# Four states' drive products move from VectorE to TensorE in a selective scan, and the join behind it is laid out anew

### Which function is being tuned?

```python
def step(h, inp):
    dt_t, B_t, C_t, u_t = inp
    dA = jnp.exp(dt_t[..., None] * A)
    h = dA * h + (dt_t * u_t)[..., None] * B_t[:, None, :]
    y = jnp.einsum('bds,bs->bd', h, C_t)
    return (h, y)
_, ys = jax.lax.scan(step, h0, (T(dt), T(Bm), T(Cm), T(u)))
y = jnp.swapaxes(ys, 0, 1) + D_param * u
y = y * _silu(z)
mamba_out = jnp.einsum('ble,de->bld', y, out_proj_w)
...
out1 = _layernorm(x + mamba_out, ln1_g, ln1_b)
h = jax.nn.relu(jnp.einsum('bld,fd->blf', out1, ffn_w1) + ffn_b1)
f = jnp.einsum('blf,df->bld', h, ffn_w2) + ffn_b2
return _layernorm(out1 + f, ln2_g, ln2_b)
```

### What does the change do?

Scan: the drives of states 7, 10, 12 and 15 are made on TensorE. dt u of a pair is transposed in eight blocks into two banks (shared with the projection), ScalarE keeps them in SBUF, lays B of the four states out as diagonal 124 x 124 tiles from columns fetched element by element, and TensorE multiplies the blocks with the diagonals into the shared banks, where VectorE's scan reads them; their decays go to SBUF tiles. The shared banks are handed from state to state a half at a time. GpSimd makes the drives of 5, 9 and 13. The skip term is written into the sum's banks by ScalarE, and the gate is one product for both halves. The B rows of the four states are no longer broadcast.

Join: four buffers deep instead of two, in the order below; the roots on ScalarE and the reciprocals on VectorE in place of GpSimd's powers; the residual goes through TensorE, turned, with its gain and shift applied by ScalarE; the first layer takes 496 columns at a time. The rest of the join's code is cut here. In the tokenizer, the scan and the join, transfers of 124 rows are split into 112 and 12.

```diff
+    def act_root(self, act, s, k):
+        n = self.rows
+        act.wait_ge(self.var_ready, k)
+        act.activation(self.veps[s][0:n, :], self.var[s][0:n, :], ACT.Sqrt, bias=self.minus_half[0:n, 0:1],
+                       scale=self.gain / D).then_inc(self.veps_ready, 1)
+    def dve_rstd(self, dve, s, k):
+        n = self.rows
+        dve.wait_ge(self.veps_ready, k)
+        dve.reciprocal(self.rstd[s][0:n, :], self.veps[s][0:n, :]).then_inc(self.rstd_ready, 1)
...
+EVEN_ROWS = HALF // 16 * 16
+PIECES = (slice(0, EVEN_ROWS), slice(EVEN_ROWS, HALF))
+MOVED = 16 * len(PIECES)
+def move_rows(eng, out, source, done, **how):
+    for rows in PIECES:
+        eng.dma_start(out[rows], source[rows], **how).then_inc(done, 16)
...
-    POOL_DRIVES = (5, 10, 15)
+    POOL_DRIVES = (5, 9, 13)
+    PE_DRIVES = (7, 10, 12, 15)
+    BLOCKS = PAIR // HALF
     LEAD = 4
     EARLY = 3
-    DVE_DRIVES = [n for n in range(STATES) if n not in POOL_DRIVES]
-    NDVE, NPOOL = len(DVE_DRIVES), len(POOL_DRIVES)
+    DVE_DRIVES = [n for n in range(STATES) if n not in POOL_DRIVES + PE_DRIVES]
+    NDVE, NPOOL, NPE = len(DVE_DRIVES), len(POOL_DRIVES), len(PE_DRIVES)
     LAST = DVE_DRIVES[-1]
+    BEHIND = {1: 7, 4: 10, 6: 12, 8: 15}
+    LAID_BEHIND = {0: 0, 1: 1, 7: 2, 10: 3}
...
                 def project(t, s):
-                    pe.wait_ge(out_kept, number(t, s))
+                    if not is_job(t, s, PAIRS - 1):
+                        pe.wait_ge(turned_kept, (number(t, s) + 2) * KH)
+                    pe.sem_inc(seen, 1)
...
                     last.then_inc(out_done, 1)
...
+                def turn(t, s, k):
+                    pe.wait_ge(dtu_ready, number(t, s) + 1)
+                    if not is_job(t, s, 0):
+                        pe.wait_ge(scanned, ((number(t, s) - 1) * STATES + PE_DRIVES[-1]) * KH + KH + k + 1)
+                    for q in range(BLOCKS):
+                        last = pe.transpose(shared_ps[0:HALF, k, q * P:(q + 1) * P],
+                                            dtu[s][:, k, q * HALF:(q + 1) * HALF], ident[:, :])
+                    last.then_inc(turned, 1)
+                def make_drive(t, s, n):
+                    j = PE_DRIVES.index(n)
+                    pe.wait_ge(laid, (number(t, s) * NPE + j + 1) * BLOCKS)
+                    if j == 0:
+                        pe.wait_ge(turned_kept, (number(t, s) + 1) * KH)
+                        pe.wait_ge(out_kept, number(t, s))
+                    pe.sem_inc(seen, 1)
+                    for k in halves:
+                        if j:
+                            pe.wait_ge(scanned, (number(t, s) * STATES + PE_DRIVES[j - 1]) * KH + KH + k + 1)
+                            pe.sem_inc(seen, 1)
+                        for q in range(BLOCKS):
+                            last = pe.matmul(shared_ps[:, k, q * HALF:(q + 1) * HALF], dtuT[0:HALF, k, q, :],
+                                             diag[j][0:HALF, q, :], start=True, stop=True)
+                        last.then_inc(pe_driven, 1)
                 def pair(t, s):
                     if not is_job(t, s, 0):
-                        pe.wait_ge(gated_ready, number(t, s) * KH)
-                    pe.wait_ge(ins_in[s], t * 16 + 16)
-                    for k in halves:
-                        pe.matmul(y_ps[k][:, 0:PAIR], d_diag[k][:, :], ins[s][:, U, k, :], start=True, stop=False)
-                    if not is_job(t, s, 0):
+                        pe.wait_ge(gated_ready, number(t, s))
                         project(*job_before(t, s))
+                    pe.wait_ge(y_ready, (number(t, s) + 1) * KH)
                     for n in range(STATES):
                         add_up(t, s, n)
+                        if n in BEHIND:
+                            make_drive(t, s, BEHIND[n])
+                    if not is_job(t, s, PAIRS - 1):
+                        for k in halves:
+                            turn(*job_after(t, s), k)
+                for k in halves:
+                    turn(0, 0, k)
...
                 def feed(t, s, n):
-                    count = number(t, s) * STATES + n
+                    if n in PE_DRIVES:
+                        j = PE_DRIVES.index(n)
+                        before = number(t, s) * STATES + PE_DRIVES[j - 1] - (STATES if j == 0 else 0)
+                        if j == 0 and is_job(t, s, 0):
+                            before = -1
+                    else:
+                        before = number(t, s) * STATES + n - (2 if n - 1 in PE_DRIVES else 1)
                     for k in halves:
                         dt = ins[s][:, DT, k, :].rearrange("p (b t) -> p b t", b=2)
-                        act.wait_ge(scanned, count * KH + k - KH + 1 + KH)
-                        act.activation(decay[k][:, :, 1:L], dt[:, :, 1:L], ACT.Exp,
+                        act.wait_ge(scanned, (before + 1) * KH + k + 1)
+                        act.activation((kept_decay if n in PE_DRIVES else decay)[k][:, :, 1:L], dt[:, :, 1:L], ACT.Exp,
                                        scale=a_neg[:, k, n:n + 1]).then_inc(decay_ready, 1)
+                def keep_turned(t, s, k):
+                    act.wait_ge(turned, number(t, s) * KH + k + 1)
+                    act.activation(dtuT[0:HALF, k, :, :], shared_ps[0:HALF, k, :].rearrange("t (q c) -> t q c", q=BLOCKS),
+                                   ACT.Copy).then_inc(turned_kept, 1)
+                def lay(t, s, j):
+                    act.wait_ge(bT_in[s], (t + 1) * MOVED * NPE)
+                    if not is_job(t, s, 0):
+                        act.wait_ge(pe_driven, ((number(t, s) - 1) * NPE + j + 1) * KH)
+                    for q in range(BLOCKS):
+                        act.activation(diag[j][0:HALF, q, :], ident[0:HALF, 0:HALF], ACT.Copy,
+                                       scale=bT[s][0:HALF, j, q:q + 1]).then_inc(laid, 1)
+                def start_sum(t, s):
+                    act.wait_ge(ins_in[s], t * 16 + 16)
+                    if not is_job(t, s, 0):
+                        act.wait_ge(gated_ready, number(t, s))
+                    for k in halves:
+                        act.activation(y_ps[:, k, 0:PAIR], ins[s][:, U, k, :], ACT.Copy,
+                                       scale=d_par[:, k:k + 1]).then_inc(y_ready, 1)
...
-                        if n == LAST and not is_job(t, s, PAIRS - 1):
+                        if n == LAST - 1 and not is_job(t, s, PAIRS - 1):
                             keep_dtu(*job_after(t, s))
-                        if n == EARLY + 3 and not is_job(t, s, 0):
+                        if n in LAID_BEHIND:
+                            lay(t, s, LAID_BEHIND[n])
+                        if n == EARLY and not is_job(t, s, 0):
+                            for k in halves:
+                                keep_turned(t, s, k)
+                            start_sum(t, s)
+                        if n == EARLY + 2 and not is_job(t, s, 0):
                             keep_out(*job_before(t, s))
                 keep_dtu(0, 0)
+                for k in halves:
+                    keep_turned(0, 0, k)
+                start_sum(0, 0)
...
+                    elif n in PE_DRIVES:
+                        source = shared_ps
                     else:
                         dve.wait_ge(driven, number(t, s) * NDVE + DVE_DRIVES.index(n) + 1)
                         source = drive[n % DEPTH]
...
                         dve.wait_ge(parted, count - DEPTH + 1)
                     for k in halves:
                         dve.wait_ge(decay_ready, count * KH + k + 1)
-                        dve.tensor_tensor_scan(state[n % DEPTH][:, k, :], decay_ps[k][:, 0:PAIR], source[:, k, :], 0.0,
+                        if n in PE_DRIVES:
+                            dve.wait_ge(pe_driven, (number(t, s) * NPE + PE_DRIVES.index(n)) * KH + k + 1)
+                        factor = decay_sb[k] if n in PE_DRIVES else decay_ps[k]
+                        dve.tensor_tensor_scan(state[n % DEPTH][:, k, :], factor[:, 0:PAIR], source[:, k, 0:PAIR], 0.0,
                                                ALU.mult, ALU.add).then_inc(scanned, 1)
                 def gate(t, s):
                     dve.wait_ge(summed, (number(t, s) + 1) * STATES)
                     dve.wait_ge(out_done, number(t, s))
-                    for k in halves:
-                        dve.tensor_tensor(gated[k][:, :], ins[s][:, SZ, k, :], y_ps[k][:, 0:PAIR],
-                                          ALU.mult).then_inc(gated_ready, 1)
+                    dve.tensor_tensor(gated[:, :, :], ins[s][:, SZ, :, :], y_ps[:, :, 0:PAIR],
+                                      ALU.mult).then_inc(gated_ready, 1)
...
-        AT_ONCE = 2
+        AT_ONCE, DEEP = 2, 4
...
+                def first_layer(t, s):
+                    pe.wait_ge(o1T_ready, job(t, s) + 1)
+                    wait_job(pe, hid_ready, t, s, 1, per=UNITS)
+                    pe.sem_inc(seen, 1)
+                    for k in halves:
```

(124 more changed lines are left out.)

232 lines of the change are left out of this document (95 added, 137 removed).

### What did one profiled run look like?

How to read it: one execution, slowest core, us unless ns; L and a number is a source line. 1 busy time by engine, 2 the same in 40 slices (tenths; PEclk the granted TensorE clock), 3 DMA queues, 4 the chain that set the end, 5 groups by cost and what they waited for, 6 DMA issues and landing times. The chain is left out here.

```text
span 3965.5 us, 62288 instructions
## 1 busy us (share of the span) xinstructions
PE 3148.5 (79%) x17010; PEld 1801.2 (45%) x17010; DVE 2933.7 (74%) x4105; ACT 1679.5 (42%) x3130; POOL 2246.8 (57%) x1359
## 2 busy tenths in 40 slices
PE   8969966677777777777777585699898995799999
PEld 4545532233233233333233475466576775455555
DVE  2459969999999999999999577444454337455655
ACT  2247754444444444444444233344343333334443
POOL 2237769888888988998998575222211003122222
PEclk9979979999999998998998776799998995899999
DMA  2224455555555555555554222010100111333332
GB/s 84 70 100 173 179 198 188 194 197 197 195 195 191 199 196 190 200 197 188 201 196 163 62 82 63 23 26 24 30 26 19 35 35 49 83 73 74 74 73 56
DMA packets 203459, 475.61 MB, mean 120 GB/s; under 512 B 52232, under 2 KB 119160, under 8 KB 195192
## 3 DMA queue, kind: packets, MB, share of 16 engines
q1 hardware_dynamic: 203384, 474.69, 36.8%
HBM read 390.79 MB, written 79.74 MB: 119 GB/s over the span
## 5 line engine op out<-in xcount | busy, mean ns | idle before, releaser
L1006 POOL TENSOR_TENSOR scan.part<-scan.state,scan.bc 128x992 f32<-128x992 f32 x512 | 1158.4, 2287 | 167.4 <-DVE scan.state L954 91.9
L840 PE MATMUL scan.y_ps<-scan.part,keep.ident 128*128 128x496 f32 x2048 | 963.9, 607 | 273.2 <-POOL scan.part L1006 273.1
L893 ACT ACTIVATE scan.decay_ps<-scan.ins,scan.a_neg 128x494 f32<-128x494 f32 x1024 | 689.9, 676 | 870.0 <-DVE scan.state L954 870.0
L954 DVE TENSOR_TENSOR_SCAN scan.state<-scan.decay_ps,scan.drive 128x496 f32<-128x496 f32 x832 | 929.7, 1166 | 0.0
L840 PEld LDWEIGHTS scan.y_ps<-scan.part,keep.ident 128*128 128x128 f32 x2048 | 369.2, 194 | 845.8 <-POOL scan.part L1006 533.1
L937 DVE TENSOR_TENSOR scan.drive<-scan.dtu_ps,scan.bc 128x992 f32<-128x992 f32 x416 | 483.6, 1163 | 7.2 <-ACT scan.dtu_ps L885 7.2
L2449 POOL TENSOR_TENSOR moe2.accT<-moe2.accT,moe2.wy 128x256 f32<-128x256 f32 x217 | 157.2, 724 | 443.5 <-DVE moe2.wy L2416 443.5
L2405 DVE TENSOR_SCALAR moe2.hid<-moe2.hid_ps,moe2.b 128x256 f32<-128x256 f32 x496 | 217.2, 480 | 190.1 <-PE moe2.hid_ps L2322 190.1
L2373 ACT ACTIVATE moe2.hid<-moe2.hid_ps,moe2.b 128x256 f32<-128x256 f32 x496 | 207.8, 470 | 342.5 <-PE moe2.hid_ps L2322 342.5
L2322 PE MATMUL moe2.hid_ps<-moe2.now,moe2.w 64*128 64x256 f32 x1984 | 283.8, 405 | 6.6 <-ACT moe2.now L2386 6.6
L863 PE MATMUL scan.y_ps<-scan.ins,scan.d_diag 128*128 128x496 f32 x128 | 115.7, 1058 | 215.1 <-DVE scan.gated L961 190.8
(11 more groups left out here) (276 smaller groups left out, 5028.2 us busy)
## 6 DMA issues: line engine op xcount, KB each, us to landing
scan.bc<-rates SPq DMA_DIRECT2D x512, 496.0 KB, 4.2
scan.ins<-spill SPq DMA_DIRECT2D x32, 1488.0 KB, 8.0
spill<-min.kept SPq DMA_DIRECT2D x32, 992.0 KB
moe2.gates<-spread SPq DMA_DIRECT2D x62, 512.0 KB, 6.2
spill<-min.steps SPq DMA_DIRECT2D x32, 496.0 KB, 2.7
tok.xt<-xT SPq DMA_DIRECT2D x16, 512.0 KB, 9.6
tokens<-tok.h SPq DMA_DIRECT2D x16, 248.0 KB
tokens<-tok.xn SPq DMA_DIRECT2D x16, 248.0 KB
```

The costliest lines, as they stand in the source:

```text
L840: last = pe.matmul(y_ps[k][:, 0:PAIR], ident[:, :], part[n % DEPTH][:, k, :], start=False, stop=(n == STATES - 1))
L893: act.activation(decay[k][:, :, 1:L], dt[:, :, 1:L], ACT.Exp, scale=a_neg[:, k, n:n + 1]).then_inc(decay_ready, 1)
L954: dve.tensor_tensor_scan(state[n % DEPTH][:, k, :], decay_ps[k][:, 0:PAIR], source[:, k, :], 0.0, ALU.mult, ALU.add).then_inc(scanned, 1)
L1006: pool.tensor_tensor(part[n % DEPTH][:, :, :], state[n % DEPTH][:, :, :], over_tiles(bc[n % RING][:, 1, :], KH), ALU.mult).then_inc(parted, 1)
```

### How fast was the old version?

| | |
|---|---|
| time, median of 3 runs | 3965.47 us (3963.53 to 3965.67) |
| profiled execution: time, span | 3967.64 us, 3965.5 us |
| busy over the span | TensorE 79%, VectorE 74%, GpSimd 57%, ScalarE 42% |
| scan, 1500 to 2000 us: busy | VectorE 500.0, GpSimd 449.9, TensorE 356.4, ScalarE 227.7 us |
| join, 2300 to 2350 us: busy | TensorE 39.7, VectorE 38.8, GpSimd 36.3, ScalarE 17.6 us |

### What was expected?

VectorE, busy 500 us of 500, was taken to set the scan's pace. From 3965 us, 140 came off for the scan, 15 went back for waits and 20 came off for the join: 3820 us, range 3785 to 3875.

### Did it help?

Faster: a run takes 4.7% less time than it did.

The changed kernel takes 3776.7 us (3773.72 to 3782.46), the kernel before in the same runs 3965.57 us: the ratio is 0.9525, 95% interval 0.9508 to 0.9541. It is 188.9 us faster, more than the 145 us forecast, and 8 us beyond the fast end of the range. The profiled execution has a span of 3772.8 us, against 3965.5 us.

A forecast was written before the change was run, and what follows sets the result against it.

The forecast's parts named there:

- TensorE keeps about 10 us a job in the join and then bounds it: Join: GpSimd's powers and two passes go, TensorE then bounds a job of about 12.5 us; 20 us taken off.
- the longer pipeline: Join: the pipeline gets longer, counted against the gain, with 20 us taken for the join in all.
- The tokenizer's split stores change nothing: Tokenizer: splitting its stores was said to change nothing, so no time was entered in the sum.
- VectorE's own time per pair of sequences: Scan: four of thirteen drives leave VectorE, 4.3 us per pair, joined gate products perhaps 0.1; about 140 us over 32 pairs.
- The allowance for waits: Scan: small waits on GpSimd may pass through the four-deep rings; 15 us taken off the gain.
- GpSimd's total of 45 us per pair: Scan: GpSimd's twenty operations, 2.25 us apart, make 45.0 us a pair against VectorE's 45.6, so nothing further comes.
- TensorE in the scan: Scan: eight transposes and 32 small products per pair, at most 16 us at low clock, half at full, fit tightly.
- the feared way to the other side: Scan: drives waiting for banks hold back sums and GpSimd's buffers; pair 51 us, time about 3985 us; slower given 0.04.

### Why was the prediction right in direction and too small?

The forecast was 3820 us (3785 to 3875), faster; measured were 3776.7 us, against 3965.6 us before. Two things made the kernel faster: VectorE, which sets the pace of the scan, lost four drives per pair (97 to 103 us), and a job of the join behind the scan fell from 12.4 to 7.0 us (80 to 85 us). The main cause of the error is the join: forecast as 20 us, it gave 85 us by the trace and 79.5 us by a run (with only the join of before put back the kernel took 3856.2 us).

**The step that failed: that TensorE keeps about 10 us a job in the join and then bounds it.** It does bound it, but at 7.0 us. From 12.5 to 10 us a job would have been 40 us over 16 jobs, and for the longer pipeline the forecast took only 20. The 39.7 busy microseconds of 50 in the profile before were read as fixed work. They were work at a mean granted clock of 0.78, as TensorE's timeline before shows in neighbouring jobs:

```profile
2306.45 5.78 PE L1122 MATMUL mout.hid_ps<-mout.o1T,mout.w 128*128 128x248 f32 x16 [1.02 <-ACT mout.o1T L1167]
...
2312.06 3.58 PE L1131 MATMUL mout.f_ps<-mout.w,mout.hid 128*124 128x64 f32 x32
...
2315.48 0.59 PE L1143 MATMUL mout.turn_ps<-keep.ident,mout.y 124*128 124x124 f32 x4
...
2317.01 3.61 PE L1122 MATMUL mout.hid_ps<-mout.o1T,mout.w 128*128 128x248 f32 x16 [0.94 <-ACT mout.o1T L1167]
```

The same sixteen records of the first layer took 5.78 us at a granted clock of 0.60 and 3.61 us at 1.00. With the clock at 1.00 a job's three parts were 3.61 + 3.58 + 0.59 = 7.8 us even before. The new first layer takes 1.93 us: its products use 64 rows each, alternate between the two halves of the rows, and eight records of 496 columns take as long as four such records of 128 rows do in the scan (1.93 us). This agrees with the Trainium skill, TensorEngine Tiling (Array Packing), section "Tiling Modes", which lists two tiles for products of 64 rows and says that different tiles can work in parallel. The residual, added as four more products, takes part of that back: the second layer with it takes 4.4 us instead of 3.6.

**What opened the way to that bound.** Two things, each of which takes most or all of the join's gain away when removed alone.
- The distance between a job's dependent steps. With the changed operations and the short distances of before the kernel took 3909.1 us, 132 us more: a job of the join went from 7.0 to 16.5 us. Some 3.4 us of the difference are TensorE's waits around ScalarE's steps; most of the rest is the clock, which fell from 1.00 to 0.59 with them, so that 3.68 us stand where 1.93 us stood. The old join lost in the same way: 12.4 us a job at 0.78, for 7.8 us of work. So neither the removal of GpSimd's powers and passes nor the shorter products made the join fast: with both in place and the short distances, the join took 296 us, longer than the old 240 us. Not tested is the reverse, the old operations with the long distances. The forecast had counted the longer pipeline as a cost.
- The cut of 124 rows into 112 and 12. With whole transfers in tokenizer, scan and join the kernel took 3866.5 us, 90 us more, 54 of them in the join by the trace: a job is then held at 11.6 us by loads and stores, whose issues fill 11.2 us of it. The old join gained nothing in time from the cut (3858.0 us with it, 3856.2 us without), since its own chain still took 12.1 us a job. By the Trainium skill, DMA: Bandwidth & Descriptors, section "Why a DMA increments its semaphore by 16 and not by 1", a copy is spread over the largest number of engines up to 16 that divides the outermost sizes of both its sides: that would be 4 for 124 rows, 16 for 112 and 12 for 12. The traces agree: with whole transfers four or five packets were under way at once for 86% of the time and at least four for 98%, at 86 GB/s; with the cut it was 9.0 in the mean, at 134 GB/s. Which engines carried a transfer no run here shows.

**"The tokenizer's split stores change nothing"** failed as well: the scan starts 8.2 us earlier, and with whole transfers at 585.11 us again, 7.6 us later. In the two kernels with the old join and the split stores it starts at 581.1 us, so the amount is not sure to better than 4 us.

**The scan: mechanism right, one term too small.** VectorE's own time per pair of sequences was said to fall by about 4.4 us, to 45.6; the shortest pairs take 45.55 us instead of 50.04. Each drive is worth its full amount: with three drives on TensorE instead of four the kernel took 3811.5 us, 34.8 us more, which is 1.09 us per pair. The allowance for waits was 15 us. Measured are 0.96 us a pair over the shortest pairs, 31 us in all, and 7.9 us once, at the start, where ScalarE waits for the columns of B. Most of the 0.96 us is a wait at one state, 13, whose ring slot GpSimd frees late: 21.7 us between 620 and 2000 us, 0.73 us a pair. So the scan gave 103 us by the trace and 96.6 us by a run with only the old scan put back (3873.3 us), where 125 were forecast. GpSimd's total of 45 us per pair was read right as nearly even with VectorE, but it does not set the pace. By the trace it is the local order, a drive and the product of step and input just ahead of the awaited part; no run changed that order, so this is read and not tested.

**TensorE in the scan** held its place, as forecast. A drive's eight products take 1.95 us at the full clock, 0.24 us each where 0.2 was estimated, 440 us of 500 are busy, and the feared way to the other side, 1.5 us lost at each of four drives, did not come about (its sum was off as well: four times 1.5 us on 45.6 is 51.6 us a pair and about 3997 us, where 51 and 3985 were said): VectorE waits at none of the four states whose drives TensorE makes.

The errors had opposite signs, 65 and 8 us too little for join and tokenizer against 22 to 28 us too much for the scan. That they partly cancelled is luck: join and tokenizer alone were 73 us off, the whole 43.

### What carries over to other kernels?

Before a stage's busy time on TensorE is taken as the bound of a new order, recount it from the same products at the full clock: a stage at 0.78 with waits between dependent products went from 12.4 to 7.0 us a job once nothing was waited for, while its products at the full clock were shortened only from 7.8 to about 7.0 us, and 3.4 us of new waits cost about 6 us more through the clock. When a stage is about to get shorter, ask again what was harmless at the old pace; here whole transfers of 124 rows cost next to nothing at 12.4 us a job and held the job at 11.6 us when the engines needed only 7.0. Two engines with nearly equal totals can be paced by one local wait, so look at the order of the operations in the pair and not at the sums alone. A mean share of the transfer engines says little about room: here a share of 0.29 was four to five packets under way almost without a break, and it held the job.

### What did the runs show of the hardware that was not expected?

- Transfers of 124 rows as one piece: four stores of the join's output held the issuing queue for 8.70 us in the new join; cut into 112 and 12 rows, the eight pieces took mostly 3.35 to 3.38 us to issue. The size alone does not make it: in the old join the same four whole stores took 2.6 to 3.1 us to issue, at 12.4 us a job. What stretches the issue at 11.6 us a job was not tested.
- Whole transfers also cost the scan 34.5 us. A pair takes 47.65 us instead of 46.51 (gates at 650.76 and 2080.40 us, 30 pairs apart), and VectorE's waits behind GpSimd are 49.7 us in all. How the whole transfers lead to these waits was not tested and stays open.
- With TensorE's waits of about 3.4 us in each job of the join the granted clock was 0.53 to 0.59 over 200 us; without them it was 1.00 from 2120 to 2210 us.
